# Step-size arithmetic of one channel half moved from VectorE to GpSimd and ScalarE in a four-stage convolution and state-space kernel

**Profile.** One profiled execution on the slowest core, in us unless ns is written; L12 is line 12 of the kernel. 1 busy time (PEld: TensorE's weight loads), 2 busy tenths in 40 slices (PEclk: granted clock), 3 DMA queues, 4 the chain that ended last, 5 costly groups with the idle time before them and its releaser, 6 DMA issues.

```text
span 544.3 us, 4382 instructions; the slowest of 8 cores (529.3 to 544.3 us)
## 1 busy us (share of the span) xinstructions
PE 405.2 (74%) x1429; PEld 193.0 (35%) x1429; DVE 398.9 (73%) x450; ACT 223.3 (41%) x302; POOL 166.2 (31%) x105
## 2 busy tenths in 40 slices
PE   2439898898788599996658793788156787889776
PEld 1115465222337333962222221222013433335443
DVE  3677334466765741147999999899999999974996
ACT  3547534698521323417725664655243211301000
POOL 0300000221300000004252555645225365870562
PEclk9999767898779789557678976858666898999989
DMA  7850600030000000336535694873363964001500
GB/s 151 176 125 2 145 1 0 11 95 1 1 1 0 2 1 10 78 94 168 133 107 148 148 221 111 203 179 78 106 163 89 248 155 116 0 0 28 174 0 30
DMA packets 17169, 47.61 MB, mean 87 GB/s; under 512 B 4749, under 2 KB 6571, under 8 KB 16927
## 3 DMA queue, kind: packets, MB, share of 16 engines
q1 hardware_dynamic: 17147, 47.34, 35.2%
HBM read 31.53 MB, written 2.62 MB: 63 GB/s over the span
## 4 chain that ended last, share of the span: by engine, by line
DVE 31%; PE 19%; issue 8%; ACT 3%; DMA 2%; SPq 1%; POOLq 1%; POOL 0%; DVEq 0%; ACTq 0%
DVE delta_rows L1821 12%; DVE late L1310 6%; PE delta_rows L173 4%; PE spare L1512 3%; DVE late L1362 3%; PE ysum L1501 3%; PE ysum L1593 1%; PE ysum L183 1%; PE spare L1593 1%; DVE late L1821 1%; PE delta_rows L1609 1%; DVE early L1858 1%; ACT delta_rows L1703 1%; DMA late<-du_scratch 1%; PE spare L1543 1%
## 5 line engine op out<-in xcount | busy, mean ns | idle before, releaser
L1346 POOL TENSOR_TENSOR late<-late,early 128x1024 f32<-128x1024 f32 x45 | 94.2, 2105 | 164.7 <-DMA late<-du_scratch 75.1
L1821 DVE TENSOR_TENSOR_SCAN delta_rows<-delta_rows,late 128x1024 f32<-128x1024 f32 x42 | 96.1, 2287 | 5.2 <-ACT delta_rows L1703 5.2
L1703 ACT ACTIVATE delta_rows<-delta_rows,w_nega 128x1024 f32<-128x1024 f32 x48 | 52.1, 1087 | 109.1 <-PE delta_rows L1609 108.9
L1609 PE MATMUL delta_rows<-dstk,w_sel 96*128 96x512 f32 x96 | 45.4, 561 | 60.0 <-DVE late L1362 54.9
L1362 DVE TENSOR_TENSOR late<-delta_rows,early 128x1024 f32<-128x1024 f32 x42 | 51.3, 1222 | 1.2
L1609 PEld LDWEIGHTS delta_rows<-dstk,w_sel 96*128 96x128 f32 x96 | 18.6, 232 | 94.5 <-DVE late L1362 73.4
L1310 POOL TENSOR_TENSOR late<-late 128x768 f32<-128x768 f32 x20 | 38.6, 1951 | 27.6 <-DVE late L1929 18.3
L590 DVE SCALAR_TENSOR_TENSOR early<-early,late,h 96x512 f32<-96x512 f32 x24 | 17.7, 738 | 36.8 <-ACT early L797 36.7
L1310 DVE TENSOR_TENSOR late<-late 128x768 f32<-128x768 f32 x30 | 43.7, 1488 | 0.0
L1501 PE MATMUL ysum<-late,w_ysel 128*32 128x512 f32 x192 | 41.3, 776 | 0.7 <-DVE late L1362 0.7
L1593 PE MATMUL spare<-late,w_eye 128*128 128x384 f32 x100 | 37.5, 516 | 4.5 <-DVE late L1310 4.1
(11 more groups left out here) (228 smaller groups left out, 688.2 us busy)
## 6 DMA issues: line engine op xcount, KB each, us to landing
late<-du_scratch SPq DMA_DIRECT2D x48, 512.0 KB, 5.8
dstk<-early SPq DMA_DIRECT2D x16, 192.0 KB, 3.7
early<-late SPq DMA_DIRECT2D x21, 128.0 KB, 2.4
late<-late SPq DMA_DIRECT2D x4, 567.0 KB
early<-bc_scratch SPq DMA_DIRECT2D x4, 512.0 KB, 7.3
late<-late SPq DMA_DIRECT2D x4, 504.0 KB, 5.3
du_scratch<-early SPq DMA_DIRECT2D x4, 384.0 KB, 3.1
late<-late SPq DMA_DIRECT2D x2, 697.5 KB, 7.8
```

The lines of the kernel that those rows point to most:

```text
L1346: engine.tensor_tensor(hs[q % 6][:], du[q % 3][:], bst[par][:], ALU.mult).then_inc(s_dbu[k].sem, 1)
L1609: mm = nc.tensor.matmul(pd[q % 2][:, half(h)], sel, dstk[j][:, half(h)], start=True, stop=True)
L1703: nc.scalar.activation(pd[q % 2][:], pd[q % 2][:], ACT.Exp, scale=env["nega"][:, c * NG + g:c * NG + g + 1]).then_inc(s_da.sem, 1)
L1821: nc.vector.tensor_tensor_scan(state(img, q)[:], pd[q % 2][:], hs[q % 6][:], 0.0, ALU.mult, ALU.add).then_inc(s_h.sem, 1)
```

**Timings so far.**

| | before |
|---|---|
| time, median of 3 runs | 546.21 us (544.6 to 552.67) |
| profiled execution, span of the slowest core | 544.3 us |
| DVE busy | 398.9 us, 73% |
| PE busy | 405.2 us, 74% |
| ACT busy | 223.3 us, 41% |
| POOL busy | 166.2 us, 31% |
| 250 to 300 us (first steps of image 0's scan): DVE, ACT, POOL busy | 47.69, 28.30, 21.37 us |
| chain that ended last: DVE, PE, issue | 31%, 19%, 8% of the span |
| scans L1821 on that chain | 12% of the span |

**Task.**

```python
dt_lin = dt @ W_dt.T + b_dt
delta = jax.nn.softplus(dt_lin + b_dt)
A = -jnp.exp(A_log)
...
def step(h, inp):
    u_t, d_t, B_t, C_t = inp
    dA = jnp.exp(d_t[..., None] * A)
    h = dA * h + (d_t * u_t)[..., None] * B_t[:, None, :]
    y_t = jnp.einsum('bdn,bn->bd', h, C_t)
    return (h, y_t)
```

**Change tried.** For half 1 the arithmetic on `sv` and `sl` runs on GpSimd in steps 4 to 8 (`late_step`). VectorE's two fused operations, each with a constant and a tensor, are taken apart: the part with the constant (minus 1, minus ln 1) is an Identity of ScalarE with a bias, and the part with the tensor one of GpSimd. So five operations of VectorE become two of ScalarE and five of GpSimd. ScalarE's cast to the high part stands in step 8 in place of 6, the write of `delta * u` in step 7 in place of 5, the stacking in step 9 in place of 7. Half 0 keeps its operations on VectorE.

```diff
--- before.py
+++ after.py
@@ -1055,6 +1055,9 @@
 YLAG = 5
 HLAG = 1
 
+LATE_STEPS = (4, 5, 6, 7, 8)
+LATE_UPPER, LATE_WRITE, LATE_STACK = 8, 7, 9
+
 RINGS = 7
 
 STACK = DC // 2
@@ -1159,7 +1162,7 @@
         sw, sl = (early.take([DC, L]).bitcast(F32R) for n in range(2))
         sv, sr = (early.take([DC, L]) for n in range(2))
         dstk = [ctx.enter_context(nc.sbuf_tensor(f"dstk{j}", [DC, L], F32R)) for j in range(4)]
-        ones, ln_one, eps = (early.take([C, 1]) for n in range(3))
+        ones, ln_one, minus_ln_one, minus_one, eps = (early.take([C, 1]) for n in range(5))
 
         st2, st3 = (early.take([C, 24]) for i in range(2))
 
@@ -1204,7 +1207,7 @@
         g3 = group_norm_signals(sem, "gn3")
         bank_full = [sem(f"bank{i}_full") for i in range(SPARE)]
         bank_read = [sem(f"bank{i}_read") for i in range(SPARE)]
-        s_ln = Signal(sem("softplus_ln"), 2)
+        s_ln = Signal(sem("softplus_ln"))
         s_delta = Signal(sem("delta_done"), 2)
         s_hi = Signal(sem("hi_done"), 2)
         s_lo = Signal(sem("lo_done"), 2)
@@ -1231,8 +1234,9 @@
         ready = sem("c_ready")
         front_chain = sem("front_chain")
         tail_chain = sem("tail_chain")
-        act_chain = Signal(sem("c_act_chain"), 8)
+        act_chain = Signal(sem("c_act_chain"), 9)
         late_chain = sem("late_chain")
+        late_ready = sem("late_pieces_ready")
         FRONT_LINKS, TAIL_LINKS, LATE_LINKS = 6, 3, 3
 
         block = ctx.enter_context(nc.Block())
@@ -1430,9 +1434,9 @@
                         load_du(b, par, q + AHEAD)
                     if front and q + AHEAD >= NSCAN:
                         load_du(b + 1, 1 - par, q + AHEAD - NSCAN)
-                    if scan and q == 5:
+                    if scan and q == LATE_WRITE:
                         write_du(b, par, 1)
-                    if scan and q == 7:
+                    if scan and q == LATE_STACK:
                         stack(b, 1)
                     if front:
                         if q == 13:
@@ -1482,7 +1486,7 @@
                     t.wait_ge(s_rot_copied, n - 1)
                 inverse_rows(nc, env, 1, n, rot[n % 2]).then_inc(s_rot, 1)
 
-            t.wait_ge(ready, 3)
+            t.wait_ge(ready, 4)
 
             def skip_term(b, c, uc):
 
@@ -1645,8 +1649,11 @@
 
         @block.scalar
         def _(a):
-            a.wait_ge(ready, 3)
+            a.wait_ge(ready, 4)
             nc.scalar.activation(ln_one[:], ones[:], ACT.Ln).then_inc(ready, 1)
+            a.wait_ge(ready, 5)
+            nc.scalar.activation(minus_ln_one[:], ln_one[:], ACT.Identity, scale=-1.0).then_inc(ready, 1)
+            a.wait_ge(ready, 6)
 
             def turn(b, use, front=False, scan=False, tail=False):
                 par = b % 2
@@ -1689,7 +1696,13 @@
                 def logarithm(f, c):
 
                     wait(a, act_chain, f, 4 * c + 4)
-                    nc.scalar.activation(sl[:].bitcast(F32), sv[:], ACT.Ln).then_inc(s_ln.sem, 1)
+                    if c == 0:
+                        nc.scalar.activation(sl[:].bitcast(F32), sv[:], ACT.Ln).then_inc(s_ln.sem, 1)
+                        return
+                    nc.scalar.activation(sl[:].bitcast(F32), sv[:], ACT.Ln).then_inc(act_chain.sem, 1)
+                    nc.scalar.activation(sv[:], sv[:], ACT.Identity, bias=minus_one[:, 0:1]).then_inc(late_ready, 1)
+                    wait(a, act_chain, f, 4 * c + 5)
+                    nc.scalar.activation(sl[:].bitcast(F32), sl[:].bitcast(F32), ACT.Identity, bias=minus_ln_one[:, 0:1]).then_inc(late_ready, 1)
 
                 def upper(f, c):
 
@@ -1720,7 +1733,7 @@
                             exponential(b, 1)
                         if q == 3:
                             logarithm(b, 1)
-                        if q == 6:
+                        if q == LATE_UPPER:
                             upper(b, 1)
                     if front:
                         if q in (7, 11):
@@ -1765,17 +1778,40 @@
             nc.gpsimd.memset(eps[:], EPS).then_inc(ready, 1)
             nc.gpsimd.memset(seq_dt[:, 0:KCONV - 1], 0.0).then_inc(ready, 1)
             nc.gpsimd.memset(ones[:], 1.0).then_inc(ready, 1)
+            nc.gpsimd.memset(minus_one[:], -1.0).then_inc(ready, 1)
             for w in range(2):
 
                 nc.gpsimd.memset(env["prod"][1][w][:, :, :, NF:FPAD], 0.0).then_inc(s_pad, 1)
-            p.wait_ge(ready, 3)
+            p.wait_ge(ready, 4)
+
+            def late_step(lc, b, u1, n):
+
+                value = sl[:].bitcast(F32)
+                if n in (0, 1):
+                    p.wait_ge(late_ready, 2 * b + n + 1)
+                if n:
+                    lc.wait()
+                if n == 0:
+                    lc.step(nc.gpsimd.tensor_tensor(sv[:], sv[:], sw[:].bitcast(F32), ALU.subtract))
+                elif n == 1:
+                    lc.step(nc.gpsimd.tensor_tensor(value, value, sv[:], ALU.subtract))
+                elif n == 2:
+                    lc.step(nc.gpsimd.tensor_tensor(value, sr[:], value, ALU.add))
+                elif n == 3:
+                    nc.gpsimd.tensor_tensor(sv[:], value, u1[:], ALU.mult).then_inc(s_delta.sem, 1)
+                else:
+                    wait(p, s_hi, b, 2)
+                    nc.gpsimd.tensor_tensor(sl[:], value, sw[:].bitcast(F32), ALU.subtract).then_inc(s_lo.sem, 1)
 
             def turn(b, use, front=False, scan=False, tail=False):
                 par = b % 2
+                lc = Chain(p, late_chain, LATE_LINKS, b)
                 for q in range(NSCAN):
                     if scan:
                         if q in POOL_IN[b]:
                             inflow(p, nc.gpsimd, b, par, q, 1)
+                        if q in LATE_STEPS:
+                            late_step(lc, b, u[par][1], LATE_STEPS.index(q))
                         if q - 2 in POOL_HC[b]:
                             times_c(p, nc.gpsimd, b, par, q - 2, 1)
                     for d, step in ((b - 2, NSCAN + q), (b - 1, q)):
@@ -1783,7 +1819,8 @@
                             if on_pool(d, n):
                                 wait_operands(p, d, n)
                                 tap_product(nc.gpsimd, d, n).then_inc(s_mul[1].sem, 1)
-
+                if scan:
+                    assert lc.n == LATE_LINKS, lc.n
 
             turns(p, turn)
 
@@ -1806,12 +1843,12 @@
                 v.wait_ge(s_xi, n + 1)
                 times_spectrum(nc, env, 1, n, spec[n % 2], s_prod)
 
-            v.wait_ge(ready, 4)
+            v.wait_ge(ready, 6)
 
             def turn(b, use, front=False, scan=False, tail=False):
                 par = b % 2
                 f, d = b + 1, b - 1
-                fc, tc, lc = Chain(v, front_chain, FRONT_LINKS, f), Chain(v, tail_chain, TAIL_LINKS, d), Chain(v, late_chain, LATE_LINKS, b)
+                fc, tc = Chain(v, front_chain, FRONT_LINKS, f), Chain(v, tail_chain, TAIL_LINKS, d)
                 xf, uf, af = x2[1 - par], u[1 - par], acc[1 - par]
 
                 def scan_tile(img, q):
@@ -1840,9 +1877,9 @@
                     ch.link(nc.vector.reciprocal(st[:, 18:19], st[:, 17:18]))
                     nc.vector.tensor_scalar(out_ap, in_ap, st[:, 14:15], st[:, 18:19], ALU.subtract, ALU.mult).then_inc(g["normed"].sem, 1)
 
-                def rounding(fc, f, c):
-
-                    wait(v, s_ln, f, c + 1)
+                def rounding(fc, f):
+
+                    wait(v, s_ln, f, 1)
                     fc.step(nc.vector.scalar_tensor_tensor(out=sv[:], in0=sv[:], scalar=-1.0, in1=sw[:].bitcast(F32),
                                                            op0=ALU.add, op1=ALU.subtract))
 
@@ -1885,12 +1922,8 @@
                         scan_tile(b, q - 1)
                     if scan and q not in POOL_IN[b]:
                         inflow(v, nc.vector, b, par, q, 0)
-                    if scan and q == 4:
-                        rounding(lc, b, 1)
-                    if scan and q == 5:
-                        step_sizes(lc)
                     if front and q == 18:
-                        rounding(fc, f, 0)
+                        rounding(fc, f)
                     if front and q == 19:
                         step_sizes(fc)
                     if q < HLAG and tail:
@@ -1937,12 +1970,6 @@
                         if not scan and q == 23:
                             sums_out(v, nc.vector.tensor_copy, d, 0)
                     if scan:
-                        if q == 4:
-                            log1p(lc)
-                        if q == 5:
-                            step_times_u(lc, u[par], 1)
-                        if q == 7:
-                            lower(b, 1)
                         if q == 15:
                             gated(b, 0, u[par][0], gate0)
                     if b < 0:
@@ -1972,8 +1999,6 @@
                     assert fc.n == FRONT_LINKS, fc.n
                 if tail:
                     assert tc.n == TAIL_LINKS, tc.n
-                if scan:
```

(1 more changed line is left out.)

**Predicted.** The prediction took VectorE to bound the kernel where the change acts (busy 39.27 of 40.00 us in image 1). It summed 18 - 5 - 2 = 11 us gained, giving 535 us, range 529 to 543.

**Outcome.** New time over old: 1.0133, so slower.

The change made the kernel slower. The changed kernel takes 555.2 us (median of 4 runs, 553.67 to 558.52), the kernel before 546.75 us beside it (4 runs, 544.6 to 552.67); the ratio is 1.0133, with a 95% interval from 1.0083 to 1.0183. The profiled execution's slowest core, core 6, has a span of 552.2 us.

The account below looks back on a forecast made before the run.

Parts of the forecast that it names:

- 7 us of cost: GpSimd taking back about 3 us in image 0 and 2 us in image 1, plus 2 us for later stacking and VectorE overlap.
- Together about 18 us leave VectorE: Five operations in each image: 10.5 us in image 0 and about 7.5 us in image 1 leave VectorE and the path.
- GpSimd takes back 3 + 2 us: Steps 6 to 9: GpSimd becomes the limit, taking back about 3 us in image 0 and 2 us in image 1.
- 2 more are lost to the stacking and overlap: Later stacking frees tile 10's load but pushes tile 12's; 2 us lost for that and overlap with VectorE.
- Two ScalarE passes hide in 2.80 us of idle time: Ahead of tile 4's decay: two added passes, about 1.1 us each, should hide in idle time before the next decay.
- The way to the other side, 562 us: Late GpSimd products for tiles 6 to 9, late stacking for tile 12: scan waits net 8 us per image; no separate chance.

**Why the prediction was wrong.**

The forecast was 535 us, faster by 11 us; measured was 555.2 us, slower by 8.5 us (ratio 1.0133), outside the range of 529 to 543 us. **The main cause of the measured outcome is a move of addresses by 8 bytes**: two new one-column constants stand ahead of the tiles `u`, `bst` (B) and `cst` (C) in one arena, a block of SBUF from which tiles are cut one behind the other. It slows GpSimd's 45 products of B and `delta * u` from 2105 to 2452 ns in the mean (2.00 to 2.35 us for an undisturbed one), and its six products with C likewise. With the two columns put at the end instead, the changed kernel has the ratio 1.0007 (0.9983 to 1.0031) in place of 1.0133; with two unused columns put into the kernel before and nothing else, it goes from 550.52 to 556.84 us. There VectorE, with unchanged work, is busy for 225.8 us in place of 220.3 over both scans and idle as before (7.8 and 7.6 us): it is held up behind longer GpSimd operations. The parts add up, in ratios to the kernel before, each step one edit:

| kernel | ratio | step |
|---|---|---|
| changed, old addresses, early table load, GpSimd's five operations cut to a column | 0.9855 | |
| the same with the full operations | 0.9937 | +4.5 us, GpSimd's work |
| the same with ScalarE's wait at the start | 1.0007 | +3.8 us, late table load and what follows it |
| the change as made | 1.0133 | +6.9 us, addresses |

(Each step is the difference of the ratios times 547 us. By the intervals of the two ratios, my estimate is that each holds to 2 or 3 us.) Against a forecast of 18 us of gain and 7 us of cost, the gain was 10 us smaller, the costs that it had named were 2.5 us smaller, and 10.7 us came from two costs that it did not name.

Point by point:

- *"Together about 18 us leave VectorE", so 18 us leave the path.* This step failed in size. VectorE was busy 39.27 of 40 us there, and the five operations summed to 10.5 us in image 0. But with them cut to one column in the kernel before, the time fell by 5.8 us (ratio 0.9894): over both scans VectorE's busy time fell by 11 us, not 18, and its idle time rose by 5 us. Both reasons are in the trace. The scan of a tile needs its decay from ScalarE, that one its rows from TensorE, and these wait for the product of an earlier tile on VectorE; with the operations gone VectorE waited 1.59 and 0.64 us for decays that it had not waited for before. And three of the durations that I added (2.92, 2.90, 2.21 us) were those of 1.2 us operations that lay under one of GpSimd; at 1.2 us each the ten operations are 12 us. Full occupation was read as a bound by one engine, when a loop of three engines stood just behind it.
- *GpSimd takes back 3 + 2 us, 2 more are lost to the stacking and overlap.* The size was near: GpSimd's operations cost 4.5 us. The place was not. In image 0 the scans of tiles 7, 8 and 9 waited 2.73, 0.71 and 1.06 us for its products in the changed kernel, as said, but with both side effects taken away the five operations lengthen image 0's scan by 0.8 us (103.5 to 104.3) and image 1's by 4.6 us (115.0 to 119.6). In image 1 the cost came by a way that the forecast lacked: a one-column operation of VectorE took 5.13 us until two GpSimd operations in a row had ended, and an operation over 1024 columns 5.04 us, where it had taken 0.81 to 2.42 us. No loss at tile 12 from the stacking is seen: its last issue ended at 300.06 us, and the chain of waits into tile 12's scan at 315.94 runs through TensorE's sum and convolution and ScalarE.
- *Two ScalarE passes hide in 2.80 us of idle time.* This held within a tile. They took 1.13 us each, and the scan of tile 4 waited 1.51 us for its decay. Compare the two kernels in which the five operations are cut to a column, on GpSimd with these passes and on VectorE without them: in the median over the cores the scan of tile 4 starts 19.5 us after the first one with the passes, against 17.7 us, and that of tile 5 at 22.7 against 22.6 us, so nothing is left of the delay.
- *Terms that the forecast did not have.* The new constants' addresses, 6.9 us, and the new wait at ScalarE's start, 3.8 us, of which the trace shows the table load's 1.28 us on the path; how the rest comes about is open. Both were in the diff, in a line that allocates and in a line that waits, outside of the arithmetic that I priced. The start term was in plain sight: the load of the square root's table (1.28 us) ran ahead of its input in the kernel before.
- *The way to the other side, 562 us, by late products and a late stacking.* The side was right, the cause was not. Late products cost their part of 4.5 us, which alone leaves the kernel faster than before (0.9937).

Without its two side effects the change is worth 0.6%, its interval 0.3 to 0.9%: about 8 us come off the path (0.9855), and GpSimd's work takes 4.5 of them back.

**What to carry to other kernels.**

Read the lines of a diff that allocate and that wait as closely as the ones that compute: a constant put ahead of other tiles moves all of them, and a wait at an engine's start can push a table load behind a later wait. New small tiles go behind the large ones. Before summing durations as a gain, follow the loop that feeds the busy engine, and count an operation stretched by another engine at its undisturbed duration. A series of GpSimd operations without gaps holds up VectorE's operations on SBUF, however small, so work moved there may do better with gaps; no run here placed the same work so.

**What the runs showed that I had not expected.**

**GpSimd's speed depends on how its two inputs lie to each other.** All its two-input operations over 1024 columns of float32 take either 2.00 or 2.35 us undisturbed. By the allocation order, the tiles' distances in bytes past a multiple of 4096 from their arena's start are: 0 for `du` and `hs`, 12 for `sw`, `sl`, `sv` and `sr`, and for `u`, `bst` and `cst` 216 in the kernel before and 224 in the changed one.

| inputs | distances | us |
|---|---|---|
| `du`, `bst` before | 0, 216 | 2.00 |
| `du`, `bst` changed | 0, 224 | 2.35 |
| `sl`, `u` changed | 12, 224 | 2.00 |
| `sl`, `u`, old addresses | 12, 216 | 2.35 |
| `sv`, `sw` in both | 12, 12 | 2.35 |

The five pairs fit one reading: of each 16 bytes, both inputs start in the same half in the slow cases and in different halves in the fast ones (216 and 12 leave 8 and 12 when divided by 16, 224 and 0 leave 0). It supposes that the arenas themselves start alike, and other periods than 16 were not tried, so it is a pattern and not shown as the rule. What is shown is that 8 bytes turn 2.00 into 2.35 us and back. VectorE's product of the scan's result in PSUM and `cst`, 1.22 us before and changed, doesn't show it. The Trainium skill, "GPSIMD Engine Reference", section 3.1, puts a two-input elementwise operation at about 2.6 cycles an element; at its 1.2 GHz my estimate from that is 2.2 us for 1024 columns, between the two levels measured.

**An operation of one column can take 5 us.** The recorded duration of a VectorE operation includes its wait for GpSimd: 0.15 us with the series broken up, 4.43 us with products of 2.00 us, 5.13 us with products of 2.35 us.
